# The first layer's softmax sums inverted by ScalarE, half of the ternary scaling on VectorE, and a new order of steps

## The diff under test

The list of steps gets `I.0.g`, in which ScalarE makes the inverse of the sums of group g as exp(-ln(sum)) over all 512 columns; `N` of layer 0 waits for it in place of its own reciprocal. In layer 1 the reciprocal stays. Four of the eight ternary chunks (1, 3, 5, 7) are scaled and rounded by VectorE. `N` steps of groups 0 to 2 now stand in the list themselves, where before each followed the fourth `W` of its group. The whole list is in a new order. Its part on layer 0's attention is shown; the other parts are reordered too.

```diff
+ROUNDED_BY_DVE = (1, 3, 5, 7)
...
+    load.O0 rows.0.1 abs.6 V.0.3.2 M.0.3.0.0 M.0.3.3.1 M.0.2.0.0 V.0.1.2 load.t0 abs.7 M.0.3.0.1 maskin M.0.3.1.1
+    load.t1 M.0.3.1.0 w.O0 V.0.2.2
...
 LAYER0_ATTENTION = """
-    S.0.0.0 means tern.0 load.t0 S.0.0.1 load.t1 load.t2 W.0.0.0 S.0.0.2 maskrow W.0.0.1 tern.1 S.0.0.3 load.t3
-    rows.0.2 W.0.0.2 S.0.1.0 tern.2 W.0.0.3 load.t4 S.0.1.1 W.0.1.0 S.0.1.2 load.x1 W.0.1.1 tern.3 S.0.1.3 load.t5
-    W.0.1.2 rows.0.3 S.0.2.0 tern.4 W.0.1.3 S.0.2.1 load.t6 bo.0 W.0.2.0 S.0.2.2 W.0.2.1 S.0.2.3 tern.5 W.0.2.2
-    S.0.3.0 W.0.2.3 S.0.3.1 W.0.3.0 tern.6 S.0.3.2 W.0.3.1 S.0.3.3 tern.7 N.0.3.0 N.0.3.1 N.0.3.2 w.K1 W.0.3.2
-    W.0.3.3 P.0.0 load.t7 P.0.1 O.0.0 s.norm2.0 N.0.3.3 load.K1 n.norm2.0 O.0.1 late.0 C.0.0 s.norm2.1 O.0.2 K.1.2.0
-    s.norm2.2 n.norm2.1 K.1.2.2 K.1.0.2 O.0.3 C.0.1 R.0.0 n.norm2.2 K.1.1.2 s.norm2.3 U.0.0 n.norm2.3 K.1.3.0 C.0.2
-    R.0.1 K.1.3.1 C.0.3 A.0.0
+    S.0.0.0 load.t2 S.0.0.1 means W.0.0.0 tern.0 S.0.0.2 W.0.0.1 S.0.0.3 W.0.0.2 rows.0.2 load.t3 tern.1 S.0.1.0
+    load.t4 load.t5 maskrow W.0.0.3 tern.2 S.0.1.1 tern.3 W.0.1.0 S.0.1.2 rows.0.3 W.0.1.1 load.x1 I.0.0 S.0.1.3
+    W.0.1.2 S.0.2.0 N.0.0 tern.4 W.0.1.3 S.0.2.1 W.0.2.0 N.0.1 S.0.2.2 W.0.2.1 tern.5 I.0.1 S.0.2.3 W.0.2.2 S.0.3.0
+    tern.6 W.0.2.3 tern.7 S.0.3.1 W.0.3.0 S.0.3.2 N.0.2 W.0.3.1 S.0.3.3 load.t6 I.0.2 N.0.3.0 I.0.3 N.0.3.1 N.0.3.2
+    W.0.3.2 W.0.3.3 P.0.0 w.K1 P.0.1 O.0.0 s.norm2.0 N.0.3.3 load.t7 O.0.1 load.K1 O.0.2 s.norm2.1 K.1.3.0 s.norm2.2
+    n.norm2.0 n.norm2.1 C.0.0 O.0.3 K.1.2.2 late.0 K.1.3.1 C.0.1 n.norm2.2 R.0.0 K.1.2.0 K.1.2.1 R.0.1 s.norm2.3
+    C.0.2 K.1.0.2 U.0.0 n.norm2.3 R.0.2 b2 C.0.3
 """
 
...
         steps.append(step)
-        if step[0] == "W" and step[2:] in [(g, SC - 1) for g in range(NG - 1)]:
-            steps.append(("N", *step[1:3], None))
...
+            def invert_sums(l, g):
+
+                if g > 0:
+                    act.wait_ge(o_normed, len([piece for piece in DIVIDED if piece[:2] < (l, g)]))
+                after(act, pv_done, (l, g, SC - 1))
+                nc.scalar.activation(sum_sb[:, :], bank[pv_banks(g)[1]], ACT.Ln).then_inc(sums_logged.sem, 1)
+                after(act, sums_logged, g)
+                nc.scalar.activation(sum_sb[:, :], sum_sb[:, :], ACT.Exp, scale=-1.0).then_inc(sums_inverted.sem, 1)
 
...
-                elif st[0] == "tern":
+                elif st[0] == "I":
+                    invert_sums(*st[1:])
+                elif st[0] == "tern" and st[1] not in ROUNDED_BY_DVE:
 
...
             def ternary(j):
 
                 part = slot(f"t{j}")
-                after(dve, tern_scaled, j)
+                if j in ROUNDED_BY_DVE:
+                    landed(dve, f"t{j}")
+                    nc.vector.tensor_scalar(part, part, wscale[:, j // 4:j // 4 + 1], ROUND, ALU.mult, ALU.add)\
+                        .then_inc(tern_rounded.sem, 1)
+                    after(dve, tern_rounded, j)
+                else:
+                    after(dve, tern_scaled, j)
                 nc.vector.tensor_scalar(part, part, -ROUND, 1.0, ALU.add, ALU.min).then_inc(tern_clipped.sem, 1)
...
                     m = DIVIDED.index(piece) + 1
-                    nc.vector.reciprocal(sum_sb[:, cols], sums[:, cols]).then_inc(inverted, 1)
-                    dve.wait_ge(inverted, m)
+                    if l == 0:
+                        after(dve, sums_inverted, g)
+                    else:
+                        nc.vector.reciprocal(sum_sb[:, cols], sums[:, cols]).then_inc(inverted.sem, 1)
+                        after(dve, inverted, piece)
                     nc.vector.tensor_tensor(o_sb[:, cols], values[:, cols], sum_sb[:, cols], ALU.mult).then_inc(o_normed, 1)
                     dve.wait_ge(o_normed, m)
```

More of the change, by code:

```diff
@@ L93 @@
 LAYER0_MAXIMA = """
[L94 to L98, removed]
@@ L99 @@
-    M.0.1.2.0 Q.0.3 rows.0.0 M.0.1.0.1 M.0.2.3.1 K.0.3.2 M.0.2.1.0 K.0.2.0 M.0.2.2.1 load.a6 load.a7 M.0.1.0.0
-    V.0.3.2 M.0.2.2.0 abs.4 M.0.3.0.0 rows.0.1 M.0.2.1.1 K.0.3.1 M.0.2.0.0 M.0.3.3.1 abs.5 V.0.1.2 M.0.3.0.1
-    M.0.3.2.1 M.0.3.2.0 M.0.2.3.0 abs.6 V.0.0.2 M.0.3.1.1 M.0.3.3.0 M.0.2.0.1 load.O0 abs.7 M.0.3.1.0 w.O0 V.0.2.2
+    const opening s.norm0.0 n.norm0.0 ctx.1 s.norm0.1 V.0.0.0 V.0.1.0 load.x0 load.c1 n.norm0.1 V.0.2.0 load.K0
+    load.c2 V.0.3.0 load.a2 s.norm0.2 w.K0 load.Q0 s.norm0.3 V.0.3.1 ctx.2 load.a1 n.norm0.2 V.0.2.1 V.0.0.1
@@ new lines @@
+    n.norm0.3 K.0.0.2 load.a0 X.0.0 w.Q0 K.0.1.2 X.0.1 K.0.1.1 X.0.2 X.0.3 K.0.0.0 Q.0.0 K.0.0.1 Q.0.1 load.a3
+    V.0.1.1 M.0.0.3.0 abs.0 M.0.0.0.0 M.0.0.2.0 bias.0 K.0.1.0 M.0.0.3.1 abs.1 bo.0 Q.0.2 M.0.1.3.0 load.a4 abs.2
+    M.0.1.2.0 M.0.0.1.0 K.0.2.2 M.0.1.0.1 M.0.0.2.1 K.0.2.1 M.0.1.2.1 M.0.0.1.1 K.0.3.0 M.0.1.3.1 M.0.0.0.1 load.a6
+    abs.3 rows.0.0 K.0.3.2 M.0.1.1.1 M.0.2.1.1 M.0.2.3.0 Q.0.3 M.0.2.2.1 M.0.2.2.0 K.0.2.0 load.a5 M.0.2.1.0
+    M.0.1.1.0 M.0.1.0.0 V.0.0.2 abs.4 load.a7 M.0.2.3.1 M.0.3.2.0 K.0.3.1 M.0.3.3.0 M.0.3.2.1 M.0.2.0.1 abs.5
@@ L112 @@
 """
 LAYER0_NET = """
[L115 to L118, removed]
+    U.0.1 A.0.0 load.V1 K.1.0.1 R.0.3 Z.0.0 U.0.2 A.0.1 K.1.1.2 bias.1 Z.0.1 K.1.1.0 G.0.0 U.0.3 A.0.2 mask
+    s.norm1.0 Z.0.2 G.0.1 load.Q1 A.0.3 s.norm1.1 Z.0.3 n.norm1.0 K.1.1.1 w.V1 K.1.3.2 G.0.2 s.norm1.2 G.0.3
@@ L119 @@
+    n.norm1.1 s.norm1.3 n.norm1.2 bo.1 n.norm1.3 load.O1 w.Q1 V.1.3.1 K.1.0.0 X.1.0 X.1.1 X.1.2 X.1.3 late.1 V.1.2.0
+    Q.1.0 w.O1 Q.1.2 Q.1.1
 """
 LAYER1_MAXIMA = """
-    Q.1.1 M.1.0.3.1 M.1.0.0.0 M.1.0.1.0 bo.1 E.1.0.3.1 E.1.0.0.0 V.1.1.1 Q.1.2 M.1.1.1.1 E.1.0.1.0 E.1.0.3.0
-    E.1.0.2.0 M.1.0.3.0 V.1.2.1 M.1.0.2.0 E.1.0.2.1 M.1.1.3.0 V.1.3.2 E.1.0.1.1 M.1.0.2.1 M.1.2.1.0 M.1.2.0.1
-    M.1.0.1.1 M.1.2.1.1 M.1.2.0.0 E.1.0.0.1 V.1.0.0 M.1.1.3.1 E.1.3.2.1 L.1.0 M.1.0.0.1 load.g1 M.1.1.0.0 M.1.1.0.1
@@ L125 @@
[L125 to L129, removed]
+    M.1.0.3.1 M.1.0.0.0 M.1.0.1.0 E.1.0.3.1 Q.1.3 E.1.0.0.0 V.1.1.1 E.1.0.1.0 M.1.1.1.1 M.1.0.2.0 E.1.0.2.0
@@ new lines @@
+    E.1.0.3.0 M.1.0.3.0 M.1.1.3.0 E.1.0.2.1 V.1.3.2 M.1.0.2.1 E.1.0.1.1 M.1.1.0.1 M.1.1.3.1 E.1.0.0.1 V.1.2.1
+    M.1.0.1.1 M.1.0.0.1 M.1.2.1.1 V.1.2.2 M.1.1.2.0 M.1.2.0.0 M.1.2.3.0 M.1.2.1.0 V.1.0.0 L.1.0 E.1.3.2.1 M.1.3.2.1
+    M.1.1.0.0 M.1.3.0.1 V.1.1.2 M.1.3.1.1 E.1.3.0.1 E.1.3.1.1 E.1.3.0.0 M.1.2.3.1 M.1.2.2.1 M.1.1.2.1 E.1.3.1.0
+    E.1.3.2.0 M.1.3.0.0 M.1.3.1.0 M.1.2.2.0 load.g1 V.1.0.2 M.1.3.2.0 rows.1.0 M.1.2.0.1 E.1.3.3.1 V.1.0.1 M.1.3.3.1
+    M.1.3.3.0 M.1.1.1.0 rows.1.1 E.1.3.3.0 V.1.3.0 S.1.0.0 V.1.1.0 S.1.0.1 L.1.3 rows.1.2 W.1.0.0 S.1.0.2 W.1.0.1
@@ L130 @@
+    load.u1 S.1.0.3 W.1.0.2 load.g0
 """
 LAYER1_ATTENTION = """
-    S.1.2.1 split.g0 W.1.2.0 S.1.2.2 W.1.2.1 S.1.2.3 W.1.2.2 split.u0 load.g2 S.1.3.0 W.1.2.3 S.1.3.1 N.1.3.0
-    W.1.3.0 S.1.3.2 W.1.3.1 S.1.3.3 W.1.3.2 N.1.3.1
+    S.1.1.0 W.1.0.3 S.1.1.1 split.g1 rows.1.3 W.1.1.0 S.1.1.2 split.u1 load.u0 W.1.1.1 S.1.1.3 W.1.1.2 S.1.2.0
+    W.1.1.3 N.1.0 S.1.2.1 N.1.1 split.g0 W.1.2.0 S.1.2.2 W.1.2.1 S.1.2.3 W.1.2.2 split.u0 S.1.3.0 W.1.2.3 N.1.2
+    N.1.3.0 load.d0 N.1.3.1 S.1.3.1 load.u2 N.1.3.2 W.1.3.0 S.1.3.2 W.1.3.1 S.1.3.3 W.1.3.2
@@ L135 @@
 """
 EXPERTS = """
-    P.1.0 N.1.3.2 W.1.3.3 P.1.1 O.1.0 s.normE.0 O.1.1 n.normE.0 N.1.3.3 O.1.2 load.u2 load.d0 exlo inputs O.1.3
-    gateup experts
+    P.1.0 W.1.3.3 load.g2 P.1.1 O.1.0 s.normE.0 N.1.3.3 n.normE.0 O.1.1 O.1.2 exlo inputs O.1.3 gateup experts
 """
@@ L345, in program @@
     DIVIDED = [piece for piece in PIECES if piece[:2] not in NORMED]
-    inverted, o_normed = sem("inverted"), sem("o_normed")
+    o_normed = sem("o_normed")
+    inverted = count("inverted", [piece for piece in DIVIDED if piece[0] == 1])
+    sums_logged, sums_inverted = count("sums_logged", range(NG)), count("sums_inverted", range(NG))
     ohi_made, o_made = count("ohi_made", PIECES), count("o_made", PIECES)
@@ L364, in program @@
     abs_made, tot_made, tot_psum, mean_made = count("abs_made", range(8)), sem("tot_made"), sem("tot_psum"), sem("mean_made")
-    tern_scaled, tern_clipped, tern_made = (count(n, range(8)) for n in ("tern_scaled", "tern_clipped", "tern_made"))
+    tern_clipped, tern_made = (count(n, range(8)) for n in ("tern_clipped", "tern_made"))
+    tern_scaled = count("tern_scaled", [j for j in range(8) if j not in ROUNDED_BY_DVE])
+    tern_rounded = count("tern_rounded", ROUNDED_BY_DVE)
     rms_step, rms_made, b2_added = sem("rms_step"), sem("rms_made"), sem("b2_added")
@@ L1164, in max_rows, with divide_by_sums @@
                 nc.vector.transpose(m_rows[:, :], m_parts[:, :]).then_inc(mrows_made.sem, 1)
-            def divide_by_sums(l, g, t):
+            def divide_by_sums(l, g, t=None):
                 values, sums = (bank[b] for b in pv_banks(g))
```

## The program it belongs to

```python
# layer 0 attention (layer 1: the same with a mask over the keys)
Q = (ln(x) @ W_Q + b_Q); K = (ctx @ W_K + b_K); V = (ctx @ W_V + b_V)   # split in 16 heads
attn = softmax(Q @ K.T / sqrt(32)); x = x + (attn @ V) @ W_O + b_O
# layer 0 net
def weight_quant(w):
    scale = 1.0 / clip(mean(abs(w)), 1e-05)
    return clip(round(w * scale), -1.0, 1.0) / scale
def bitlinear(x, w, b): return act_quant(rmsnorm(x)) @ weight_quant(w).T + b
x = x + bitlinear(gelu(bitlinear(ln(x), w1, b1)), w2, b2)      # w1 (2048, 512), w2 (512, 2048)
# layer 1: attention with mask, then 8 experts with SwiGLU, two for each row
```

## Where the time went without the edit

| what | value |
|---|---|
| time, median of 3 runs | 432.07 us (429.36 to 440.35) |
| span of the profiled execution, slowest core | 439.8 us (8 cores: 432.5 to 439.8) |
| TensorE busy | 413.6 us (94%) |
| VectorE busy | 329.0 us (75%) |
| ScalarE busy | 241.7 us (55%) |
| 112 to 158 us (layer 0's attention): TensorE, VectorE, ScalarE busy of 46.00 | 44.93, 37.90, 43.67 us |
| quarter reciprocals on the chain at its end (159.87 and 161.96 us) | 0.96 and 0.97 us |

### Profiler output for the unedited kernel

The page is one execution under the profiler, slowest core; times in us unless marked ns, Lnnn a source line. Parts: engine busy times, 40 slices in busy tenths (PEclk is TensorE's granted clock), DMA queues, the critical chain, the costliest instruction groups (busy, mean ns, idle before and its releaser), DMA issues.

```text
span 439.8 us, 8237 instructions; the slowest of 8 cores (432.5 to 439.8 us)
## 1 busy us (share of the span) xinstructions
PE 413.6 (94%) x3329; PEld 222.2 (51%) x3329; DVE 329.0 (75%) x455; ACT 241.7 (55%) x293; POOL 49.9 (11%) x99
## 2 busy tenths in 40 slices
PE   3999999898999989999999998899999999999996
PEld 1445444334555534444444443335556477777773
DVE  3486289869778989989999778884278569888843
ACT  4545363346899941177764566468999254343210
POOL 9331000000000002313215300000000000000000
PEclk9889999989899999999999999989999999888999
DMA  7976979986558350536146233000364994989310
GB/s 217 298 250 168 230 178 231 222 255 188 195 153 279 147 192 26 113 80 178 31 82 207 64 95 108 1 1 3 99 192 130 311 355 143 288 290 309 133 38 24
DMA packets 44678, 71.49 MB, mean 163 GB/s; under 512 B 4297, under 2 KB 16586, under 8 KB 44514
## 3 DMA queue, kind: packets, MB, share of 16 engines
q1 hardware_dynamic: 44066, 69.92, 54.8%
q10 hardware_dynamic: 576, 1.05, 0.7%
HBM read 57.22 MB, written 1.05 MB: 132 GB/s over the span
## 4 chain that ended last, share of the span: by engine, by line
PE 77%; ACT 8%; DMA 5%; DVE 5%; issue 3%; SPq 1%; POOL 0%; DVEq 0%; ACTq 0%
PE banks L556 13%; PE banks L558 13%; PE banks L557 13%; PE banks L858 7%; PE banks L672 5%; PE banks L697 5%; PE banks L725 5%; ACT probs L1014 4%; PE banks L792 3%; PE banks L730 3%; DMA k_stack<-stage 3%; PE banks L810 2%; ACT raw L992 2%; DMA raw<-in_w1T 2%; DVE maxima L1140 1%
## 5 line engine op out<-in xcount | busy, mean ns | idle before, releaser
L1140 DVE TENSOR_REDUCE maxima<-banks 128x2 f32<-128x1024 f32 x64 | 74.5, 1216 | 5.8 <-PE banks L672 5.8
L1014 ACT ACTIVATE probs<-banks 128x1024 f32<-128x1024 f32 x64 | 61.8, 1026 | 4.0 <-PE banks L697 3.5
L966 ACT ACTIVATE stage<-banks,qkv_bias 128x512 f16<-128x512 f32 x32 | 22.0, 688 | 67.5 <-PE banks L558 64.1
L672 PE MATMUL banks<-k_stack,q_stack 97*128 97x512 f16 x128 | 34.1, 393 | 7.6 <-DVE maxima L1140 3.7
L1380 DVE SCALAR_TENSOR_TENSOR stage<-banks,qkv_bias,stage 128x512 f16<-128x512 f32 x32 | 23.8, 747 | 22.6 <-ACT stage L966 22.6
L697 PEld LDWEIGHTS banks<-q_stack,k_stack 99*128 99x128 f16 x384 | 25.5, 99 | 27.4 <-ACT probs L1014 18.7
L556 PE MATMUL banks<-ctx_hl,w_hi 128*128 128x512 f16 x96 | 37.7, 392 | 0.5 <-issue 0.5
L558 PE MATMUL banks<-ctx_hl,w_lo 128*128 128x512 f16 x96 | 37.8, 393 | 0.0
L557 PE MATMUL banks<-ctx_hl,w_hi 128*128 128x512 f16 x96 | 37.6, 391 | 0.0
L697 PE MATMUL banks<-q_stack,k_stack 99*128 99x128 f16 (+1 forms) x384 | 35.9, 240 | 1.7 <-ACT probs L1014 1.0
L725 PE MATMUL banks<-probs,v 128*32 128x128 f32 (+1 forms) x768 | 35.3, 318 | 0.0
(11 more groups left out here) (201 smaller groups left out, 902.4 us busy)
## 6 DMA issues: line engine op xcount, KB each, us to landing
raw<-in_gu SPq DMA_DIRECT2D x10, 1024.0 KB, 5.6
k_stack<-stage SPq DMA_DIRECT2D x72, 128.0 KB, 3.7
raw<-in_w1T SPq DMA_DIRECT2D x6, 1024.0 KB, 6.1
raw<-in_w2T SPq DMA_DIRECT2D x6, 1024.0 KB, 7.4
v<-in_gu SPq DMA_DIRECT2D x6, 1024.0 KB, 12.4
raw<-in_w SPq DMA_DIRECT2D x5, 1024.0 KB, 5.8
k_stack<-in_dw SPq DMA_DIRECT2D x5, 1024.0 KB, 7.4
q_stack<-stage SPq DMA_DIRECT2D x24, 128.0 KB, 4.2
```

What stands on the lines that cost most here:

```text
L672: mm = nc.tensor.matmul(pairs[MAX_PAIR[st]][:, i, :], q_stack[0:ROWS_MAX, h, P * t:P * t + P], k_stack[0:ROWS_MAX, h, S * c:S * c + S], st ...
L966: nc.scalar.activation(stage[:, j % STAGES, 0, :], bank[pair_bank(st)], ACT.Identity, bias=bias)\
L1014: nc.scalar.activation(probs[:, i_st % 2, 2 * j:2 * j + 2, :], pairs[j][:, :, :], ACT.Exp, scale=SCALE).then_inc(exp_done.sem, 1)
L1140: nc.vector.tensor_reduce(maxima[:, g, 2 * j:2 * j + 2, t:t + 1].rearrange("p h o -> p (h o)"), pairs[MAX_PAIR[st]][:, :, :], AX, ALU.max) ...
```

## A guess before measuring

ScalarE was taken to set the pace in the first layer's attention, TensorE hardly behind. Gains of 1.4, about 1.5, about 0.6 and 1 us, together 4 to 5 us off 432, gave 427.8 us, between 423 and 433.

## Measured

New time over old: 1.0222, so slower.

The changed kernel takes 441.22 us (440.23 to 473.45, 4 runs), the kernel before in the same rounds 431.12 us. The ratio is 1.0222, with a 95% interval of 1.0177 to 1.0267: slower by 2.2%, where 427.8 us had been forecast. The highest time, 473.45 us, is of a run in which one half of the chip had a lower clock (0.87 to 0.93) than the other, and the ratio leaves it out. The profiled execution of before (439.8 us) had a low clock in two stretches: its experts stage had a granted clock of 0.88 and took 66.6 us, against 59.6 us in the trace after, and in its opening all eight cores stood at 0.81 to 0.82 from about 19.5 to 33 us.

What follows compares the result with a forecast made beforehand.

Steps and rivals of the forecast that it cites:

- way to the other side: Opening or a maxima stage: a late load or VectorE step, and Ln, Exp holding up probabilities; some 6 us, giving 436 us.
- The other half of that way to the other side: First layer's attention: the serial pair Ln, Exp holds up the next group's probabilities; put with the late step at some 6 us.
- The term for the reordering: Other stages: steps laid anew could shorten TensorE's small waits, total idle 26 us, by 1 us net; called uncertain.
- The other terms of the sum: First layer's attention: score steps 1.4 us, first ternary chunk about 1.5 us, reciprocals after the last values about 0.6 us.
- ScalarE at the pace of TensorE: First layer's attention: ScalarE sets the pace, TensorE hardly behind; at most 0.1 us for each of some 14 steps, 1.4 us.
- Tail and first chunk: First layer's attention: Ln and Exp replace two quarter reciprocals, about 0.6 us; first ternary chunk loaded earlier, about 1.5 us.
- VectorE's relief: First layer's attention: VectorE loses 13.8 us of reciprocals, gains four passes of about 1.2 us; its 9 us mostly slack.

## Review

### Why the prediction was wrong

The main cause of the measured outcome is the new order of the opening, which the prediction had passed over: its queue of loads and its first projections no longer fit together, and TensorE gets a gap of some 3 us at about 20 us (2.8 to 4.3 us by core), after which seven of the eight cores have half the clock for some 3.5 us (one of them for twice as long). The forecast was 427.8 us (423 to 433), and the kernel took 441.22 us, 2.2% more than before. With the old opening put back, and nearly all else left new, the changed kernel took 433.56 us, 0.6% above the kernel before instead of 2.2%. With nothing but the load of x and the steps of the first norm moved forward, the kernel before took 435.26 us against 430.6 us, 1.2% more. With the whole new opening and no other change it took 436.43 us, 1.4% more.

- **The gap.** The prediction named "a load or a VectorE step late in the opening" as its way to the other side, at 436 us, but did not read the lists for it, and gave slower by over 2% a chance of 0.08. In the full list of steps the load of x, 1 MB, stands ahead of that of the second context (`load.x0 load.c1`), where it stood behind it before. In one core this context lands 16.3 us after its issue instead of 11.9, and TensorE waits 3.4 us for VectorE to make its low half, a wait this core does not have in the kernel before, nor any core with the moved work in the old order at a clock of 1.00. As means of the eight cores, TensorE was idle 10.1 us up to the first maxima, against 7.1 us with the old opening; the stage took 54.8 us against 50.3, with the same projections in it. So 3.0 of these 4.5 us are the gap, and the other 1.5 us come with the clock, 0.97 against 1.00 (one core shows 0.53 in the 3.6 us that follow the gap). The Trainium skill, on the page "TensorE: Matmul & The Clock Gate", section "HAM oscillation — how this bites in real kernels", says of a kernel whose matmuls wait for loads again and again that the next matmuls then start at the cold clock; the trace agrees in seven cores of the changed kernel, and not in the eighth, whose gap of 3.0 us was followed by a clock of 1.00. The other half of that way to the other side, Ln and Exp holding up the probabilities, was put with it at some 6 us and is smaller: with the moved work in the old order ScalarE waited 2.6 us for the sums, and the attention was 1.9 us longer.
- **The load queue.** The loads share the DMA engines: in one core they move, from 14 to 26.6 us, 306 to 346 GB/s at a share of 0.93 to 1.08, so what is put ahead is paid by what is behind. The Trainium skill, "DMA: Bandwidth & Descriptors", section "Issuing engines are not separate DMA queues", says that all loads run on the same 16 engines and interleave; the trace agrees as far as it shows, x and the second context being under way together and taking 13.3 and 16.3 us, where the context with x behind it took 11.9 us.
- **The term for the reordering.** "By 1 us net" off for the steps laid anew was the step that failed: it was guessed from TensorE's idle time of 26 us in all, and not read from the lists. It was a loss of some 8 us, 9 us away from the term: 441.22 us with the new order against 433.2 us with the same moved work in the old order, two sets of runs with nearly the same times of before (431.12 and 431.65 us). The opening accounts for 7.7 us of it, by the 433.56 us with the old opening put back. The other terms of the sum, 3.5 us in all, did not come either: without the new order the moved work left the time as it was (433.2 us), as the next points show.
- **ScalarE at the pace of TensorE.** The prediction took 0.1 us per score step, 1.4 us in all, from comparing 2.95 us in layer 0 with 2.85 us in layer 1. But the first is the mean of four steps and the second a single one. Layer 0 of the kernel before has the short step too, from 127.30 to 130.15 us, and four steps of layer 1 take 11.59 us, 2.90 us each. So the rows allowed 0.05 us per step, 0.7 us in all. The chain of the kernel before, start us, length us, what:

```profile
127.30 1.01 PE banks L725 x24
...
130.15 1.01 PE banks L725 x24
...
319.60 1.00 PE banks L725 x24
...
331.19 1.01 PE banks L725 x24
```

Of that too nothing came: four steps still took 11.79 us. ScalarE was relieved as forecast (four scalings fewer at 2.1 us, and Ln 0.60 and Exp 0.63 us where 0.657 each was taken, 4.9 us against the estimate of 5.3 us), and its wait for TensorE's scores rose from 2.0 to 6.7 us. ScalarE was busy for most of the stage, but it did not set the pace.
- **Tail and first chunk.** With the moved work alone in the old order the kernel took 433.2 us, ratio 1.0021 (0.9977 to 1.0066): no difference. What it won behind the attention, 2.0 us, where the reciprocals of the last pieces were on the chain, it lost in the attention, 1.9 us. The wait of 1.3 us ahead of the first ternary chunk is gone in the changed kernel, but the attention did not become shorter: 50.8 us against 49.4 us. With the old opening and the rest new it took 49.0 us, so its extra 1.8 us in the changed kernel go with the opening too: a clock of 0.96 against 0.99, and 0.5 us of idle time.
- **VectorE's relief** was taken as slack, and was: it lost 13.8 us of reciprocals and gained 5.1 us of scaling, and with the moved work alone the time stayed the same.

What stays open: the 0.6% that is left with the old opening may be the new order of the net. From the last values to the net's last hidden part it takes 59.8 us against 55.5 us with the moved work in the old order, 3.2 us of the difference idle time of TensorE, but the attention ahead of it is 2.3 us shorter, and the intervals of the two ratios overlap. And which part of the new opening is "the" wrong one has no single answer. The x part alone (the load of x and the first norm's steps) costs 1.2%, the rest without it 2.1% (439.85 us, with a 3.1 us wait at the third context), both together 1.4%: each makes its own gap of about 3 us, and with both the second all but vanishes (0.4 us at most). Why the rest without the x part costs 0.7% more than both was not taken apart: its opening took as long (54.6 us as the mean in both), its maxima 52.0 us against 49.7.

### What to carry to other kernels

Read a new order of steps from its first line, load queue first: for each load that is moved, ask what stands behind it and which engine needs that next. Price a gap of TensorE by its length and by the slow matmuls behind it. And work moved off an engine that is busy most of the time gains only if that engine sets the pace and not another that is nearly as busy: here the 3.5 us taken off ScalarE turned into waiting for TensorE. To find the pace, compare means over the same number of steps.

### What the runs showed of the hardware that was not expected

- A gap in TensorE's work was followed by a granted clock of 0.50 for some 3.5 us (in one core for 7 us) in some cores and not in others, and its length alone did not decide it. In the changed kernel it was so behind gaps of 2.8 to 4.3 us in seven cores, but not in core 0 (idle from 19.7 to 22.7 us, then 1.00). With the x part alone it was so in seven cores, with gaps from 2.2 us on; the eighth had one of 1.1 us and kept 1.00. With the rest of the new opening alone, all eight cores had a gap of 3.1 to 3.3 us at about 28 us, and only three fell. So the same gap is paid once, or with about half as much again.
- Two of the experiments ran on another chip: the changed kernel with the load of x and the first norm put back, and the one with the old opening and only the load of x moved forward. There the clock stood at 0.81 for 13 to 15 us of the opening in all eight cores of the first and in some of the second, and the experts stage took 64.7 and 64.4 us (means) at 0.91 and 0.92; in all other experiments it took 59.6 us at 0.99 to 1.00. The kernel before took 438.77 us there and 430.6 to 431.65 us elsewhere. The profiled execution of the kernel before shows both stretches too (0.81 to 0.82, and 0.88 with 66.6 us in its slowest core). In seven of its eight cores TensorE had no idle time at all from 15 to 33.5 us, in which this clock came and went. So a trace has to be read for its clock before its stages are compared, and ratios only within a set of rounds.
- The same new order cost 2.2% with the work it was laid for, and 5.5% with the old division of work: a schedule and the sizes of its steps can't be priced apart.
